# Loading the first context half and Wk first, projecting keys by batch, and turning x1 half a tile later

## The chip, the cores and the metric

The kernel runs on one core of one Trainium2 chip. The metric is device time of one execution in microseconds. The kernel before took 521.2 us (median of three runs, 520.95 to 521.23).

The core has five engines that run their own instruction lists and wait for one another on semaphores: TensorE (PE; its weight loads are PEld), VectorE (DVE), ScalarE (ACT), GpSimd (POOL) and SyncE (SP), which here only issues transfers. SP and ACT each issue transfers (DMA) into a queue of their own; POOL issues the indirect ones.

## The reference

Two layers on x of shape 2 x 512 x 256 (batch, rows, columns), all in float32. Cut to what matters here:

```
# layer 0: cross attention, 16 heads of 16, on a context of 2 x 1024 x 256
x = x + attention(layernorm(x) @ Wq.T + bq, ctx @ Wk.T + bk, ctx @ Wv.T + bv, mask0) @ Wo.T + bo
# layer 0: 8 experts, each row goes to one (argmax of a gate), times its gate
x = x + score * (gelu(layernorm(x) @ W1[e] + b1[e]) @ W2[e] + b2[e])
# layer 1: cross attention with a layer norm behind each of its projections
q = layer_norm(layernorm(x) @ Wq) ; k = layer_norm(ctx @ Wk) ; v = layer_norm(ctx @ Wv)
x = x + attention(q, k, v, mask1)
# layer 1: a shared expert, and 7 routed ones of which each row takes 2
x = x + shared(layernorm(x)) + sum_e w_e * expert_e(layernorm(x))
```

The masks in fact leave only the last 256 of the 1024 context rows of each batch; the kernel works on those and has a general way for other masks, which does not run here.

## The kernel before, in words

Rows of x lie with 128 rows on the partitions: tiles 0 to 3 are batch 0, tiles 4 to 7 batch 1, in `X`. The order of work on each engine is the order in which the code issues it to that engine.

**The start.** `sp_start` and `act_start` issue the first loads. SP's queue has, in this order, tiles 0 and 1 of x, the context of batch 0 (`load_keys0`, 256 columns of the transposed context), Wv, half of mask 0 and more. ACT's queue has the column constants `cols`, tiles 2 and 3 of x, Wk, the context of batch 1, the other half of mask 0, and Wq. `pe_start` waits for Wk and for both context halves (one semaphore `ct` for both), then makes the keys: for each of two column halves f of Wk, `projected_T` runs two matmuls of 512 columns (both batches at once) and signals `k_ps`. Each float32 matmul stands as two records in the trace. Behind that PE turns (transposes) the normalised rows of x of batch 0 (`turn4`), which wait for four `xn` signals: DVE makes the first two normalised tiles, ACT the other two. Then come the values, the queries, the counts over the mask, more queries and values, and the first scores.

On ACT the list is: presets of `KT` with two constants out of `cols` (`preset`), the copy of the first key half out of PSUM (`keys_compact(0)`, waits for the first `k_ps`), the normalised tiles 2 and 3, `keys_compact(1)`, and a copy of turned rows; then it issues transfers that spread the keys.

**The experts of layer 0.** `ffn0_pe` runs 16 tiles of 128 rows, tile i on expert i % 8. For each i PE turns the rows of the next tile (`turn_x(i + 1)`), multiplies by W1 (`up(i)`: 16 short matmul records), calls `mid(i)`, multiplies the tile before by W2 (`down(i - 1)`) and calls `beside(i)`. `half(i, "up")`, which is `first_maxima`, is called in the middle of `up(i)`. DVE copies each turned tile out of PSUM (`take_x`, `ffn0_dve`) before its own `beside`; ACT does the gelus, takes the outputs of the tile before (`take_y`), and then its own `beside`. Work of other stages is laid into these calls.

The rows of batch 0 need only experts' tiles 0 to 7, so they go on early: POOL gathers the outputs of the four tiles (`gather0`, one signal `got_t` each). In DVE's `beside(11)`, `combine` adds the four gathered tiles to X, each with its gate and each behind its own `got_t`; `statistics` then measures the four tiles (`bn_stats` x4, `bn_aggr` x4) and takes the inverse roots in a chain of short steps; DVE normalises tiles 0 and 1 (`normal_dve`), ACT tiles 2 and 3, each with a signal `x1_rows`. PE turns them in its `beside(12)` (`turn_batch("x1_0", ...)`), ACT and DVE copy them to XT in theirs, and PE's `mid(13)` multiplies them by layer 1's Wq (`project_batch("q1_0", ...)`).

Layer 1's attention, shared expert and routed tiles follow; the diff does not touch them.

Of the kernel before, what the change touches and what calls it, by code (L numbers as in the profile page):

```python
# [58 lines left out]
def build(nc, A, out):  # L59
# [4 lines left out]
    def sem(name):  # L64
        if name not in made:
            made[name] = ctx.enter_context(nc.semaphore(name))
        return made[name]
# [506 lines left out]
        return q.dma_start(dst[0:128:2, 2 * f + r, :], CP[64 * r:64 * r + 64, kind, f, :])  # L574

    def sp_start():
        sp.dma_start(X[:, 0:2, :], x_v[:, 0:2, :]).then_inc(sem("x0"), 16)
        load_keys0(sp, 0)
        sp.dma_start(WP[:, 1, :, :], A["L0_xattn_WvT"].rearrange("(k p) n -> p k n", p=128)).then_inc(sem("wp_1"), 16)
        load_mask0(sp, 0)  # L580
        sp.dma_start(X[:, 4:8, :], x_v[:, 4:8, :]).then_inc(sem("x1"), 16)
        load_rows(0)
        sp.dma_start(m1i, A["mask1"].rearrange("b (q p) n -> p (b q) n", p=128)).then_inc(sem("m1"), 16)
        sp.wait_ge(*compact(1, 0))
        spread(sp, QT[:, :, 0:512], 1, 0, 0).then_inc(sem("kt"), 16)
        spread(sp, QT[:, :, 0:512], 1, 1, 0).then_inc(sem("qt"), 16)
        sp.wait_ge(sem("counted"), 1)
        sp.dma_start(KT[ROW_MASK:128:32, :, :].rearrange("p g (b n) -> p (g b) n", n=FK),
                     mval0[0:4, :].unsqueeze(1).to_broadcast([4, NG * NB, FK])).then_inc(sem("masked"), 16)
        sp.wait_ge(*compact(1, 1))  # L590
        for r in range(2):
            spread(sp, QT[:, :, 0:512], 1, r, 1).then_inc(sem("qt"), 16)
        small_loads()
        load_proj(0, 3)
        sp.wait_ge(*compact(2, 1))
        for r in range(2):
            spread(sp, QT[:, :, 512:1024], 2, r).then_inc(sem("qt"), 16)
# [46 lines left out]
                  ).then_inc(sem("pads"), 1)  # L644

    def act_start():
        act.dma_start(cols[:, :, :], A["cols"]).then_inc(sem("col"), 16)
        act.dma_start(X[:, 2:4, :], x_v[:, 2:4, :]).then_inc(sem("x0"), 16)
        act.dma_start(WP[:, 0, :, :], A["L0_xattn_WkT"].rearrange("(k p) n -> p k n", p=128)).then_inc(sem("wp_0"), 16)
        load_keys0(act, 1)  # L650
        load_mask0(act, 1)
        act.dma_start(WP[:, 2, :, :], A["L0_xattn_WqT"].rearrange("(k p) n -> p k n", p=128)).then_inc(sem("wp_2"), 16)
# [50 lines left out]
            act.activation(mu1[:, q, :], m1i[:, q, :], ACT.Copy).then_inc(sem("mu1"), 1)  # L703

    def load_keys0(q, b):
        q.dma_start(CTf[:, :, b * FK:(b + 1) * FK], ctx_v[:, :, b, SK - FK:SK]).then_inc(sem("ct"), 16)

    def load_mask0(q, i):
        q.dma_start(m0i[:, 2 * i:2 * i + 2, :], A["mask0"].rearrange("(q p) n -> p q n", p=128)[:, 2 * i:2 * i + 2, :]
# [15 lines left out]
        return queries_turned(n // 4, n % 4, bank)  # L725

    def pe_start():
        def values_pair(j0):
            for j in (j0, j0 + 1):
                m = projected(4 + j // 2, j, 1, CTf, KCOLS[j])  # L730
            m.then_inc(sem("vals_ps"), 1)

        pe.wait_ge(sem("wp_0"), 16)
        pe.wait_ge(sem("ct"), 32)
        for f in range(2):
            projected_T(f, 0, f, CTf).then_inc(sem("k_ps"), 1)
        pe.wait_ge(sem("consts"), CONSTS)
        pe.wait_ge(*at(0, "xn", 4))
        for k in range(2):
# [368 lines left out]
    def rows_of(b):  # L1108
        return [X[:, 4 * b + t, :] for t in range(4)]

    def combine(v, b):

        for t in range(4 * b, 4 * b + 4):
# [2 lines left out]
                                     ).then_inc(*v.up())  # L1116
            yield
        dve.wait_ge(*v.now())

    def queries_begun(v):  # L1120

# [952 lines left out]
    def fast_pe():  # L2074
# [39 lines left out]

        def first_maxima(i, part):

            if (i, part) == (15, "up"):
                pe.wait_ge(*at(1, "qt", 1))
                pe.wait_ge(*at(1, "masked", 1))
                pe.wait_ge(sem("gelu"), NJ0 * 15)  # L2120
# [10 lines left out]
        def beside(i):  # L2131
# [5 lines left out]
            elif 7 <= i < 11:  # L2137
# [3 lines left out]
                else:  # L2141
                    pe.wait_ge(*at(1, "kt", i - 7))
                turned_heads(5, RB[0], i - 7).then_inc(sem("k_ps"), 1)
            elif i == 12:
                pe.wait_ge(sem("x1_rows"), 4)
                turn_batch("x1_0", rows_for(0, 0))
            elif i == 14:
                taken(6, "q1_0")
                taken(7, "q1_0")
# [77 lines left out]
    def fast_dve():  # L2227
# [34 lines left out]
        def beside(i):  # L2262
# [34 lines left out]
                    mask_keys(n)  # L2297
            elif i == 11:
                dve.wait_ge(sem("kept"), 16)
                whole(combine(v, 0))  # L2300
                whole(statistics(v, "x1_0", rows_of(0)))
                for j in range(2):
                    normal_dve("x1_0", j, OB[:, 0, j, :], X[:, j, :]).then_inc(sem("x1_rows"), 1)
            elif i == 12:
# [572 lines left out]
```

## Time and profile before

| what | us |
|---|---|
| median of three runs | 521.2 |
| the profiled execution | 523.77 |
| its span (first to last instruction) | 522.5 |
| PE busy | 490.4 (94%) |
| DVE busy | 259.0 (50%) |
| ACT busy | 201.1 (38%) |
| POOL busy | 85.8 (16%) |

Times below count from the start of the span. An engine's busy time says how much of the span it worked; the chain of waits, followed back from the last instruction, says which work the end hung on. The profile also has the granted clock of TensorE in each stretch, as a share of 2.4 GHz (1.00 or 0.50; a share in between is a stretch with some of both). "idle before, releaser" in a row's bracket is how long the engine had stood and what ended it.

### The profile page before, as it was taken

Reading aid. Unit: us, or ns where it says so; the run is one execution under the profiler, and the core shown is the slowest. Engines: PE = TensorE matmul, PEld = TensorE weight load, DVE = VectorE, ACT = ScalarE, POOL = GpSimd, SP = SyncE. Lnnn points to the kernel's source line nnn. Section 1 sums busy time; section 2 is a strip of 40 time slices with the busy share of each in tenths; the row PEclk is TensorE's granted clock in tenths of the full one; section 3 lists DMA queues with packets and bytes.
Section 4 is the critical chain, followed back from the end, with each engine's and each line's share of the span. In section 5 each row is a group of like instructions: output and inputs, shape, how many; then the busy total and the mean of one; then the engine's idle time right before and its main releaser. Section 6 shows DMA issues by size and latency. Waiting matters only on the chain.

```text
span 522.5 us, 8762 instructions
## 1 busy us (share of the span) xinstructions
PE 490.4 (94%) x3259; PEld 366.3 (70%) x3261; DVE 259.0 (50%) x776; ACT 201.1 (38%) x416; POOL 85.8 (16%) x124
## 2 busy tenths in 40 slices
PE   1999999999999989999999989998999999999995
PEld 0556555648989978655655356655999999999994
DVE  5468897664465445796669452521422222223220
ACT  2647555452537434455546622211122222222221
POOL 2235200004020300200000000073021221221222
PEclk9999999999999989999999999999999999999999
DMA  8721008996122300290000120087686766776712
GB/s 297 208 49 40 2 1 296 368 367 212 41 82 72 106 26 21 61 322 31 2 1 2 27 94 0 1 294 263 221 266 204 255 218 187 251 237 187 235 18 30
DMA packets 43383, 73.13 MB, mean 140 GB/s; under 512 B 3553, under 2 KB 33729, under 8 KB 43332
## 3 DMA queue, kind: packets, MB, share of 16 engines
q1 hardware_dynamic: 34580, 60.47, 34.3%
q0 software_dynamic: 4336, 6.75, 5.9%
q10 hardware_dynamic: 4416, 5.26, 3.2%
q8 instruction: 29, 0.48, 0.4%
q14 instruction: 22, 0.18, 0.1%
HBM read 56.35 MB, written 14.51 MB: 136 GB/s over the span
## 4 chain that ended last, share of the span: by engine, by line
PE 73%; DVE 12%; DMA 6%; issue 4%; ACT 2%; POOL 1%; ACTq 0%; SPq 0%; POOLq 0%; DVEq 0%
PE PS L1986 17%; PE PS L877 8%; PE PS L2001 8%; PE PS L1895 6%; PE PS L887 6%; PE PS L1906 4%; PE PS L908 3%; DVE W L1080 3%; PE PS L401 3%; PE PS L1768 3%; PE PS L380 3%; PE PS L1781 2%; PE PS L375 2%; DMA CT<-in_ctxT 2%; PE PS L896 2%
## 5 line engine op out<-in xcount | busy, mean ns | idle before, releaser
L1080 DVE TENSOR_REDUCE W<-PS 128x2 f32<-128x512 f32 x128 | 83.8, 687 | 34.7 <-PE PS L877 33.9
L1986 PE MATMUL PS<-PR,W 128*128 128x128 f32 x836 | 96.5, 275 | 0.0
L1986 PEld LDWEIGHTS PS<-PR,W 128*128 128x128 f32 x836 | 94.9, 192 | 0.1
L877 PE MATMUL PS<-W 32*128 32x256 f32 x512 | 83.2, 399 | 2.2 <-DVE W L1080 1.8
L887 PE MATMUL PS<-W 32*128 32x512 f32 x256 | 78.7, 638 | 0.2
L877 PEld LDWEIGHTS PS<-W 32*128 32x128 f32 x512 | 55.1, 184 | 24.8 <-issue 11.2
L2001 PE MATMUL PS<-W,PR 128*128 x228 | 52.5, 380 | 0.8 <-ACT PR L2719 0.8
L2770 POOL DMA_INDIRECT out<-PR,slots x19 | 29.7, 1564 | 131.3 <-ACT PR L2719 128.2
L1239 ACT ACTIVATE PR<-PS 128x512 f32<-128x512 f32 x64 | 35.1, 595 | 32.5 <-PE PS L887 32.4
L2001 PEld LDWEIGHTS PS<-W,PR 128*128 128x128 f32 x228 | 41.9, 190 | 6.1 <-issue 1.2
L1239 ACT ACTIVATE W<-PS 128x512 f32<-128x512 f32 x64 | 34.5, 596 | 22.1 <-PE PS L887 21.8
L2022 DVE TENSOR_TENSOR PR<-PR,PS 128x512 f32<-128x512 f32 x19 | 13.1, 689 | 58.8 <-PE PS L1986 58.8
L1895 PE MATMUL PS<-XT,W 128*128 128x512 f32 x88 | 40.1, 596 | 0.0
L887 PEld LDWEIGHTS PS<-W 32*128 32x128 f32 x256 | 24.0, 183 | 13.3 <-issue 6.6
L1768 PE MATMUL PS<-PR,W 128*128 128x128 f32 x256 | 32.6, 282 | 0.0
L1768 PEld LDWEIGHTS PS<-PR,W 128*128 128x128 f32 x256 | 31.2, 199 | 0.3 <-issue 0.3
L1781 PE MATMUL PS<-W,PR 128*128 128x256 f32 x128 | 31.0, 382 | 0.0
L1895 PEld LDWEIGHTS PS<-XT,W 128*128 128x128 f32 x88 | 16.2, 190 | 16.5 <-issue 16.1
L1906 PE MATMUL PS<-W,PR 128*128 128x256 f32 x96 | 24.4, 399 | 2.9 <-DVE PR L1940 1.9
L1812 ACT ACTIVATE PR<-PS,b1c 128x128 f32<-128x128 f32 x64 | 18.2, 368 | 22.7 <-PE PS L1768 16.3
L1906 PEld LDWEIGHTS PS<-W,PR 128*128 128x128 f32 x96 | 19.0, 201 | 11.0 <-issue 5.8
L1781 PEld LDWEIGHTS PS<-W,PR 128*128 128x128 f32 x128 | 23.0, 190 | 3.4 <-issue 1.0
(271 smaller groups left out, 586.3 us busy)
## 6 DMA issues: line engine op xcount, KB each, us to landing
W<-in_rguT SPq DMA_DIRECT2D x19, 1408.0 KB
W<-in_L_ffn_W SPq DMA_DIRECT2D x16, 512.0 KB, 9.5
W<-in_rdT SPq DMA_DIRECT2D x5, 768.0 KB, 9.5
scratch_rows<-W SPq DMA_DIRECT2D x1, 2860.0 KB
VR<-scratch_rows SPq DMA_DIRECT2D x19, 130.0 KB, 5.5
W<-in_mask SPq DMA_DIRECT2D x2, 1024.0 KB, 12.6
scratch_x<-W SPq DMA_DIRECT2D x1, 2048.0 KB, 13.9
PR<-scratch_x SPq DMA_DIRECT2D x16, 128.0 KB, 2.2
```

The costliest lines, as they stand in the source:

```text
L877: m = pe.matmul(PS[:, bank, q * FK:(q + 1) * FK], QT[r:r + 32, g, c:c + 128], KT[r:r + 32, g, b * FK:(b + 1) * FK], start=True, stop=True)
L887: pe.matmul(PS[:, bank, :], KT[r:r + 32, g, b * FK + kb * 128:b * FK + (kb + 1) * 128], QT[r:r + 32, g, 512 * b:512 * (b + 1)], start=True ...
L1080: dve.tensor_reduce(NM[:, s % 2, q:q + 2, c], PS[:, m_bank(use), :].rearrange("p (q n) -> p q n", q=2), AX, ALU.max).then_inc(sem("m_free" ...
L1239: act.activation(PX[s % 2][:, HEADS_W[k], :], PS[:, e_bank(use), :], ACT.Exp).then_inc(sem("e_free"), 1)
L1768: m = pe.matmul(PS[:, up_bank(i), j * 128:(j + 1) * 128], W[:, o:o + 128], XS0[:, i % 2, k, :], start=(k == 0), stop=(k == 1))
L1781: pe.matmul(PS[:, bk, 0:D], HT0[:, i % 2, j, :], W[:, o:o + D], start=(j == 0), stop=False)
L1812: act.activation(HT0[:, i % 2, j, :], PS[:, up_bank(i), j * 128:(j + 1) * 128], ACT.Gelu, bias=b1c[:, c:c + 1]).then_inc(sem("gelu"), 1)
L1895: m = pe.matmul(PS[:, 2 * (n % 2) + w, :], W[:, k * 2 * F1 + o:k * 2 * F1 + o + 128], XT[:, k, 512 * b:512 * b + 512], start=(k == 0), sto ...
L1906: m = pe.matmul(half(4 + t // 2, t), HS[:, n % 2, t * 128:(t + 1) * 128], W[:, o:o + D], start=(j == 0 and t % 2 == 0), stop=(j == NJ1 - 1 ...
L1986: m = pe.matmul(PS[:, bank, j * 128:(j + 1) * 128], W[:, o:o + 128], XS[:, r % 2, k, :], start=(k == 0), stop=(k == 1))
L2001: m = pe.matmul(PS[:, 6, 0:D], HT[:, r % 2, j, :], W[:, bass.ds(slot * SLOT + o, D)], start=(j == 0), stop=(j == NJ1 - 1))
L2770: ins = pool.indirect_dma_start(out, off, YO[:, r % 2, :], None, compute_op=ALU.add)
```

## The change

SP's queue starts with the context of batch 0 and has tiles 0 and 1 of x second. ACT's queue starts with Wk, then tiles 2 and 3 of x, then `cols`; the context of batch 1 stays fourth. The context halves signal two semaphores, `ct_0` and `ct_1`. The keys are made batch by batch: PE waits for `ct_0`, runs both column halves of Wk on 256 columns, waits for `ct_1`, and runs both again; `k_ps` is signalled in the second round.

In the experts of layer 0, `combined_statistics` takes each tile of batch 0 in turn: wait for its gather, add, wait for the add, `bn_stats`; `bn_aggr` and the inverse roots come behind the fourth (`deviations`). PE's turn of these rows, and its wait for `x1_rows`, go from `beside(12)` to the middle of `up(13)`.

```
     def sp_start():
+        load_keys0(sp, 0)
         sp.dma_start(X[:, 0:2, :], x_v[:, 0:2, :]).then_inc(sem("x0"), 16)
-        load_keys0(sp, 0)
...
     def act_start():
+        act.dma_start(WP[:, 0, :, :], A["L0_xattn_WkT"].rearrange("(k p) n -> p k n", p=128)).then_inc(sem("wp_0"), 16)
+        act.dma_start(X[:, 2:4, :], x_v[:, 2:4, :]).then_inc(sem("x0"), 16)
         act.dma_start(cols[:, :, :], A["cols"]).then_inc(sem("col"), 16)
-        act.dma_start(X[:, 2:4, :], x_v[:, 2:4, :]).then_inc(sem("x0"), 16)
-        act.dma_start(WP[:, 0, :, :], A["L0_xattn_WkT"].rearrange("(k p) n -> p k n", p=128)).then_inc(sem("wp_0"), 16)
         load_keys0(act, 1)
...
     def pe_start():
+        def keys_half(f, b):
+            for k in range(2):
+                m = pe.matmul(half(f, b), WP[:, 0, k, f * 128:(f + 1) * 128], CTf[:, k, b * FK:(b + 1) * FK],
+                              start=(k == 0), stop=(k == 1))
+            return m
...
         pe.wait_ge(sem("wp_0"), 16)
-        pe.wait_ge(sem("ct"), 32)
-        for f in range(2):
-            projected_T(f, 0, f, CTf).then_inc(sem("k_ps"), 1)
+        for b in range(NB):
+            pe.wait_ge(sem(f"ct_{b}"), 16)
+            for f in range(2):
+                m = keys_half(f, b)
+                if b:
+                    m.then_inc(sem("k_ps"), 1)
...
+    def combined_statistics(v):
+        for t in range(4):
+            dve.wait_ge(*got(t))
+            settle(v, dve.scalar_tensor_tensor(X[:, t, :], OB[:, 0, t, :], gw[:, 0, t:t + 1], X[:, t, :], ALU.mult, ALU.add))
+            dve.bn_stats(ST[:, COLUMN["x1_0"] + t, :], X[:, t, :]).then_inc(*v.up())
+        yield from deviations(v, "x1_0")
...
         def first_maxima(i, part):
-            if (i, part) == (15, "up"):
+            if (i, part) == (13, "up"):
+                pe.wait_ge(sem("x1_rows"), 4)
+                turn_batch("x1_0", rows_for(0, 0))
+            elif (i, part) == (15, "up"):
...
-            elif i == 12:
-                pe.wait_ge(sem("x1_rows"), 4)
-                turn_batch("x1_0", rows_for(0, 0))
...
             elif i == 11:
                 dve.wait_ge(sem("kept"), 16)
-                whole(combine(v, 0))
-                whole(statistics(v, "x1_0", rows_of(0)))
+                whole(combined_statistics(v))
```

How the order moves. First, the head of PE's list (CT is the context, WP the weights, PS is PSUM), before:

```order
L380 MATMUL PS<-CT,WP 128x512 [waits barrier_Pool_Activation_PE_DVE_SP_release,ct,wp_0]
L380 MATMUL PS<-CT,WP 128x512 x3
L375 MATMUL PS<-ident,PR 128x128 [waits xn,consts]
L375 MATMUL PS<-ident,PR 128x128 x7
L401 MATMUL PS<-WP,CT 128x256 [waits wp_1]
```

and after:

```order
L730 MATMUL PS<-CT,WP 128x256 [waits barrier_Pool_Activation_PE_DVE_SP_release,ct_0,wp_0]
L730 MATMUL PS<-CT,WP 128x256 x3
L730 MATMUL PS<-CT,WP 128x256 [waits ct_1]
L730 MATMUL PS<-CT,WP 128x256 x3
L375 MATMUL PS<-ident,PR 128x128 [waits xn,consts]
L375 MATMUL PS<-ident,PR 128x128 x7
```

Four matmuls of 512 columns behind one wait became two groups of four of 256 columns, each behind its own context half.

Second, PE's list around experts' tiles 12 and 13 (L1783 is the last matmul of `down(11)`, L1754 `turn_x(14)`, L1768 `up(13)`, L375 the turn of x1, L401 `project_batch`), before:

```order
L1783 MATMUL PS<-W,onesb 128x256
L375 MATMUL PS<-ident,W 128x128 [waits free7,free6,x1_rows]
L375 MATMUL PS<-ident,W 128x128 x7
L1754 MATMUL PS<-ident,PR 128x128 [waits xs_ready,xl2]
L1754 MATMUL PS<-ident,PR 128x128
L1768 MATMUL PS<-PR,W 128x128 [waits gelu,xs_ready]
L1768 MATMUL PS<-PR,W 128x128 x7
L401 MATMUL PS<-WP,XT 128x256 [waits free6,free7,wp_2]
```

and after (L1800, L1771 and L1785 are L1783, L1754 and L1768 of before):

```order
L1800 MATMUL PS<-W,onesb 128x256
L1771 MATMUL PS<-ident,PR 128x128 [waits xs_ready,xl2]
L1771 MATMUL PS<-ident,PR 128x128
L1785 MATMUL PS<-PR,W 128x128 [waits gelu,xs_ready]
L1785 MATMUL PS<-PR,W 128x128 x3
L375 MATMUL PS<-ident,W 128x128 [waits free7,free6,x1_rows]
L375 MATMUL PS<-ident,W 128x128 x7
L1785 MATMUL PS<-PR,W 128x128 x4
L401 MATMUL PS<-WP,XT 128x256 [waits free6,free7,wp_2]
```

The turn now stands behind `turn_x(14)` and half of `up(13)`, and half of `up(13)` stands between it and the projection.

Third, DVE's list in its `beside(11)` (the gathered outputs are in W, their gates in gw), before:

```order
L1115 SCALAR_TENSOR_TENSOR X<-W,gw,X 128x256 [waits got_1]
L1115 SCALAR_TENSOR_TENSOR X<-W,gw,X 128x256 [waits got_2]
L1115 SCALAR_TENSOR_TENSOR X<-W,gw,X 128x256 [waits got_3]
L433 BN_STATS ST<-X 128x6 [waits dve_fast]
L433 BN_STATS ST<-X 128x6 x3
L437 BN_AGGR MV<-ST 128x2 [waits dve_fast]
```

and after:

```order
L1133 SCALAR_TENSOR_TENSOR X<-W,gw,X 128x256 [waits got_2]
L1134 BN_STATS ST<-X 128x6 [waits dve_fast]
L1133 SCALAR_TENSOR_TENSOR X<-W,gw,X 128x256 [waits got_3]
L1134 BN_STATS ST<-X 128x6 [waits dve_fast]
L1160 BN_AGGR MV<-ST 128x2 [waits dve_fast]
```

Before, the four `BN_STATS` stood behind the fourth add; now one stands behind each add, and only one behind the last gather.

## Rows read from the trace of the kernel before

**Rows 1.** The page, chain that ended last, by engine.

```profile
PE 73%; DVE 12%; DMA 6%; issue 4%; ACT 2%; POOL 1%; ACTq 0%; SPq 0%; POOLq 0%; DVEq 0%
```

**Rows 2.** Timeline, first issues on ACT's queue: start us, us, engine, line.

```profile
0.82 0.44 ACTq L647 DMA_DIRECT2D cols<-in_cols  x1
...
2.29 0.49 ACTq L706 DMA_DIRECT2D CT<-in_ctxT  x1
...
3.33 0.76 ACTq L652 DMA_DIRECT2D WP<-in_L_xattn_WqT  x1
```

**Rows 3.** Transfers of the first 40 us: queue, KB each, us to landing.

```profile
X<-in_x ACTq DMA_DIRECT2D x1, 256.0 KB, 4.6
CT<-in_ctxT SPq DMA_DIRECT2D x1, 256.0 KB, 4.9
WP<-in_L_xattn_WkT ACTq DMA_DIRECT2D x1, 256.0 KB, 6.3
...
CT<-in_ctxT ACTq DMA_DIRECT2D x1, 256.0 KB, 8.6
WP<-in_L_xattn_WqT ACTq DMA_DIRECT2D x1, 256.0 KB, 12.9
```

**Rows 4.** Timeline of the engines from 4 to 18 us.

```profile
4.18 1.28 ACT L687 ACT_TABLE_LOAD   x1 [4.18 <-DMA cols<-in_cols]
...
5.48 2.19 ACT L687 ACTIVATE W<-W,cols 128x1024 f32<-128x1024 f32 x2
5.97 1.41 DVE L433 BATCH_NORM_STATS2 ST<-X 128x6 f32<-128x256 f32 x4 [3.58 <-DMA X<-in_x]
...
10.28 0.73 DVE L468 TENSOR_SCALAR PR<-X,MV,NW 128x256 f32<-128x256 f32 x2
...
10.98 6.40 PE L380 MATMUL PS<-CT,WP 128*128 128x512 f32 x8 [10.98 <-DMA CT<-in_ctxT]
...
14.77 0.69 ACT L692 ACTIVATE W<-PS,cols 128x512 f32<-128x512 f32 x1 [7.11 <-PE PS L380]
15.36 1.08 ACT L472 ACTIVATE PR<-X,NW 128x256 f32<-128x256 f32 x2
```

**Rows 5.** The chain in order of time: start us, us, what.

```profile
17.38 0.87 PE PS L375 x8
...
26.98 1.14 PE PS L877 x8
```

**Rows 6.** Line L380, PE, to 30 us: ns min/median/max, first and last start.

```profile
L380 PE MATMUL PS<-CT,WP x8: 593/1061/1193, 11.0 to 16.8; 128*128 128x512 f32 x8
```

**Rows 7.** Timeline from 180 to 192 us.

```profile
180.60 1.95 PE L1768 MATMUL PS<-PR,W 128*128 128x128 f32 x16
...
181.07 1.41 DVE L433 BATCH_NORM_STATS2 ST<-X 128x6 f32<-128x256 f32 x4
...
184.12 0.27 PE L1783 MATMUL PS<-W,onesb 128*128 128x256 bf16 x1
...
185.37 1.09 ACT L472 ACTIVATE W<-X,NW 128x256 f32<-128x256 f32 x2 [4.40 <-DVE NW L446]
185.37 0.73 DVE L468 TENSOR_SCALAR W<-X,MV,NW 128x256 f32<-128x256 f32 x2
186.02 0.41 DVE L1824 COPY PR<-PS 128x256 f32<-128x256 f32 x1
186.37 1.12 ACT L1812 ACTIVATE PR<-PS,b1c 128x128 f32<-128x128 f32 x4
...
186.51 1.42 PE L375 MATMUL PS<-ident,W 128*128 128x128 f32 x8 [2.12 <-ACT W L472]
...
188.15 3.11 PE L1768 MATMUL PS<-PR,W 128*128 128x128 f32 x16
...
191.09 3.62 PE L401 MATMUL PS<-WP,XT 128*128 128x256 f32 x16
```

**Rows 8.** PE by stretches: us, PE busy (x), granted clock, DMA share, GB/s.

```profile
188.00:189.00 1.00, 1.00 (x6) 0.50 0.36 122
```

More of the change, by code:

```diff
@@ L705, in load_keys0 @@
     def load_keys0(q, b):
-        q.dma_start(CTf[:, :, b * FK:(b + 1) * FK], ctx_v[:, :, b, SK - FK:SK]).then_inc(sem("ct"), 16)
+        q.dma_start(CTf[:, :, b * FK:(b + 1) * FK], ctx_v[:, :, b, SK - FK:SK]).then_inc(sem(f"ct_{b}"), 16)
     def load_mask0(q, i):
```

## The prediction

> **What bounds the kernel now.** I read the chain of waits first: the reader is to see that it lies on PE for 73% of the span [rows 1]. So PE's pauses are what a change can win, and I took the timelines where PE stands. Two such places are touched. At the start PE stands until 10.98, and the bracket of its first row names the context as what ended it [rows 4]; from there the chain is PE alone, the turn of x at 17.38 and the first scores at 26.98 [rows 5]. In the experts of layer 0 the last matmul of tile 11 ends at 184.12 + 0.27 = 184.39, and the next begins at 186.51, after ACT's normalised rows [rows 7]. That pause costs twice: in 188 to 189 the granted clock is 0.50, the lower of the two levels, 1.2 GHz [rows 8], and the 16 records of an `up` that took 1.95 at 180.60 take 3.11 at 188.15 [rows 7]. The start too is at the lower rate: the keys' records have a median of 1061 ns and a shortest of 593, and the shortest is what the rate at the end of that stretch allows [rows 6].
>
> **Part 1, the loads and the keys.** The transfers first. The second context half keeps the fourth place on ACT's queue, with the same three transfers ahead of it. Before, it was issued at 2.29 and landed 8.6 later, at 10.9 [rows 2, 3]. Its large forerunners start one issue earlier, 0.44 [rows 2], so I take 10.5, with 10.0 and 10.9 as ends. Wk goes to the head: the first large transfer on that queue took 4.6 [rows 3], from 0.82 [rows 2] that is 5.4. The first context half took 4.9 as the second on SP's queue [rows 3] and now leads it, so it is no later than Wk. PE can start at about 5.4.
>
> The work of the keys does not change: the 6.40 us [rows 4] become two halves of 3.2. The first, 5.4 to 8.6, lies in time in which PE stood anyway and is free. The second runs from 10.5 to 13.7. But PE's next work waits for four normalised tiles, and two of them stand on ACT behind the copy of the first key half. Before, that copy began 14.77 - 10.98 = 3.8 after the first matmul, 3.2 of it the matmuls of f = 0 [rows 4]. Now the f = 0 matmuls of the second half take 1.6, so it begins at 10.5 + 1.6 + 0.6 = 12.7; the two tiles end 15.36 + 1.08 - 14.77 = 1.7 later [rows 4], at 14.4. So the turn begins at 14.4 in place of 17.38, 3.0 earlier, and ACT, not PE, ends that last wait.
>
> What must stay hidden: x's second transfer on ACT lands at about 1.3 + 6.3 = 7.6 (as Wk did from that place in the queue [rows 3]) in place of just under 5.97; DVE's chain from there to its normalised tiles takes 10.28 + 0.73 - 5.97 = 5.0 [rows 4], to 12.6, with 1.8 to spare. `cols` comes third, so ACT's table load and presets (1.28 + 2.19 [rows 4]) run from about 8 to 11.5, with 1.2 to spare before 12.7. Wq lands at 3.33 + 12.9 = 16.2 [rows 2, 3], and the queries behind turn and values want it at 17 or later.
>
> The clock takes some back. In the keys' row only the record that starts at 16.8 is at full rate [rows 6], so the clock rose some 5 us after the first matmul. With the second half beginning at 10.5 I expect it at about 15.6: the turn, 0.87 at full rate, runs its first 1.2 us at half rate and loses 0.6. That leaves 2.4. The ends: if the early half raises the clock, the second half takes 1.6, and the turn begins 0.8 earlier: 3.8. If the clock stays low through turn and values too (0.87, and about twice that), 2.6 are lost: 0.4. I take 2.4, as the rise measured from the start of unbroken work is the only one that a row shows.
>
> The Trainium skill says in "TensorE: Matmul & The Clock Gate", Part 1, that "the default state is throttled, and activity releases the throttle". By that rule the pause that the change puts between the halves speaks against it; taken strictly it gives the lower end, a total of 518.0.
>
> Nothing behind the start hangs on absolute time that I can see: PE runs without a pause from 17.38 to 26.98 [rows 5], and later loads are issued behind signals of this chain. So what is won at the start should stay won.
>
> **Part 2, x1's rows.** One add and one `bn_stats` behind each gather: three of the four `bn_stats` move into the waits for gathers. Four take 1.41 [rows 7], three 1.06. The steps behind are the same instructions, so the normalised tiles end at 186.46 - 1.06 = 185.4 on ACT, and DVE's copy of tile 13's rows, which stands behind its own two, ends at 186.43 - 1.06 = 185.4 [rows 7]. The extra wait behind each add costs nothing but in the fourth, where the add was waited for before, too.
>
> PE no longer meets `x1_rows` first, but its new first step, `turn_x(14)`, needs the PSUM bank that this very copy on DVE clears. So the moved turn hides nothing of the wait: PE stands from 184.39 to 185.4, 1.0 in place of 2.1. Then follow the two small transposes (0.2, two of eight that take 0.87 [rows 5]), half an `up` (0.9), the turn (0.87), the other half (0.9): the projection begins at 185.4 + 2.9 = 188.3. Before, it began at 191.09 [rows 7]: 2.8 earlier. Of this 1.1 is the shorter pause and 1.7 the stretch at 0.50 clock, if 1.0 us of standing leaves the clock up; the trace has none of that length here, so the bound is 1.1 without it, and 3.0 if the pause shrinks a little more. I take 2.8, as the pause halves.
>
> What is late next is the copy of the turned rows to XT, now with only half an `up` for cover. On ACT it stands behind four gelus (1.12 [rows 7]) that end at 186.5, so it meets the turn's first four at 187.0, and takes about 0.69, as another 128 x 512 copy did [rows 4]; DVE's, behind the second four, ends at 188.1. Cover of 0.2 remains; gone, it costs at most that copy, 0.7.
>
> **Sum.** 2.4 + 2.8 = 5.2. The profiled execution took 523.77 with a span of 522.5, so it would take 518.6; the median of the runs is 2.6 below it, and I subtract the same 5.2 from 521.2: 516.0.
>
> **Rivals.**
> - *The clock stays low through turn and values at the start.* For it: the keys are now in two pieces with some 2 us between. Against: the second piece, turn and values follow one another. Part 1 is 0.4: 518.0. Chance 0.15.
> - *The clock falls in the second place all the same.* For it: PE still stands 1.0 us. Against: that is half. Part 2 is 1.1: 521.2 - 2.4 - 1.1 = 517.7. Chance 0.12.
> - *The early half raises the clock for the second.* Part 1 is 3.8: 514.6. For it: 3.2 us of matmuls in one stretch; against: before, it rose only some 5 us after the first matmul [rows 6]. Chance 0.10.
> - *The start does not do what it says*: Wk and the first half land little before the second, since both queues now lead with a large transfer and share the same engines. Then only 2.8 is won, 518.4. Against: the 4.6 and 4.9 of [rows 3]. Chance 0.05.
> - *The clock falls or is spared at another pause*, as all later pauses shift: 1.7 either way on 516.0, 517.7 or 514.3. Chance 0.05.
> - *Slower:* the broken start keeps the clock at the lower level not only through turn and values but to the first scores. The work from 17.38 to 26.98, 9.6 us [rows 5], then takes 19.2 from 14.4, so the scores begin at 33.6, 6.6 later than before; with 2.8 won later that is 525.0. It decides from where the low stretch eats more than 3.0 + 2.8, that is when it lasts past 14.4 + 11.6 = 26.0. Chance 0.03.
>
> **How the numbers follow.** The forecast has 0.50, with 514.7 to 517.3 as its own range (the landing 0.5 either way, the rise of the clock 0.6). 514.0 to 518.6 takes in all cases but the slower one and the tails, about 8 in 10. A measurement of this kernel can tell about 0.2%, 1.0 us, from no change. Every case but the slower one is below 520.2; for mixtures of the poor ends (0.4 + 1.1 with a pause's 1.7 lost elsewhere) I give 0.05 to the same. Faster 0.92, same 0.05, slower 0.03.
>
> **What would show it.** The first matmul near 5.4 and the fifth near 10.5; the copy of the first key half on ACT near 12.7 and the turn near 14.4; the first scores near 24.6. PE's bracket ahead of `turn_x(14)` near 1.0 with DVE's copy named, no granted clock of 0.50 in the 5 us behind, and from the end of tile 11 to the projection 3.9 in place of 6.7. It is wrong if the second context half lands past 11, if x's rows come past 9.5, if the projection waits for XT, or if either clock behaves as in the rivals.

## The result: 2.8 us faster, where 5.2 were forecast

| | median us (runs) | range of the runs | ratio to before, 95% interval | span of the profiled execution |
|---|---|---|---|---|
| before | 521.21 (20) | 518.92 to 527.88 | 1 | 522.5 |
| after | 518.43 (20) | 516.75 to 521.75 | 0.9954 [0.9936, 0.9972] | 517.5 |

The medians differ by 2.8 us; the ratio says 2.4, with 1.5 to 3.3 as its interval. The forecast was 516.0. The ratio is worked out from the fast runs alone and need not be that of the two medians. The forecast was for the median; the two profiled executions differ by 523.77 - 518.8 = 5.0, nearly what the sum had, and the 518.6 that the prediction named for the profiled execution is nearly what that of after took. So the question is not where the gain went in the trace, but why the trace of before promised more than the median could give.

**The start, after.** The timeline from 4 to 26 us (start us, us, engine, line); it answers to [rows 4, 5]:

```profile
5.82 3.78 PE L730 MATMUL PS<-CT,WP 128*128 128x256 f32 x8 [5.82 <-DMA WP<-in_L_xattn_WkT]
...
8.17 1.28 ACT L687 ACT_TABLE_LOAD   x1 [8.17 <-DMA cols<-in_cols]
...
11.34 1.99 PE L730 MATMUL PS<-CT,WP 128*128 128x256 f32 x8 [1.73 <-DMA CT<-in_ctxT]
12.50 0.69 ACT L692 ACTIVATE W<-PS,cols 128x512 f32<-128x512 f32 x1 [0.85 <-PE PS L730]
13.09 1.08 ACT L472 ACTIVATE PR<-X,NW 128x256 f32<-128x256 f32 x2
...
14.32 1.06 PE L375 MATMUL PS<-ident,PR 128*128 128x128 f32 x8 [0.99 <-ACT PR L472]
...
24.14 1.14 PE L886 MATMUL PS<-W 32*128 32x256 f32 x8
```

The wait of 10.98 for the context has become 5.82 for Wk and 1.73 between the halves. The turn stands at 14.32 in place of 17.22 in the same view (17.38 is its place in the chain [rows 5]), the first scores at 24.14 in place of 26.98: 2.84 earlier. The second context half did not land earlier, though; its transfer (us to landing, issue at 2.39) against [rows 3]:

```profile
WP<-in_L_xattn_WkT ACTq DMA_DIRECT2D x1, 256.0 KB, 5.0
CT<-in_ctxT SPq DMA_DIRECT2D x1, 256.0 KB, 4.6
...
CT<-in_ctxT ACTq DMA_DIRECT2D x1, 256.0 KB, 8.9
```

**x1's rows, after.** DVE's rows from 174 to 183 us, and below them PE's from 181 to 189, answering to [rows 7]:

```profile
174.88 0.48 DVE L1133 SCALAR_TENSOR_TENSOR X<-W,gw,X 128x256 f32<-128x256 f32 x1
175.39 0.43 DVE L1134 BATCH_NORM_STATS2 ST<-X 128x6 f32<-128x256 f32 x1
...
177.43 0.47 DVE L1133 SCALAR_TENSOR_TENSOR X<-W,gw,X 128x256 f32<-128x256 f32 x1
177.93 0.43 DVE L1134 BATCH_NORM_STATS2 ST<-X 128x6 f32<-128x256 f32 x1
...
181.25 0.73 DVE L468 TENSOR_SCALAR W<-X,MV,NW 128x256 f32<-128x256 f32 x2
181.90 0.41 DVE L1841 COPY PR<-PS 128x256 f32<-128x256 f32 x1
```

```profile
181.16 0.27 PE L1800 MATMUL PS<-W,onesb 128*128 128x256 bf16 x1
182.46 0.41 PE L1771 MATMUL PS<-ident,PR 128*128 128x128 f32 x2 [1.03 <-DVE PR L1841]
182.71 1.06 PE L1785 MATMUL PS<-PR,W 128*128 128x128 f32 x8
183.60 1.04 PE L375 MATMUL PS<-ident,W 128*128 128x128 f32 x8
184.47 1.06 PE L1785 MATMUL PS<-PR,W 128*128 128x128 f32 x8
185.58 3.69 PE L401 MATMUL PS<-WP,XT 128*128 128x256 f32 x16
```

The pause is 1.03, and DVE's copy of tile 13's rows ends it. From the end of tile 11 (181.16 + 0.27 = 181.43) to the projection it takes 4.15 in place of 6.70. No bracket stands at DVE's adds: no gather was waited for. In before, the fourth add waited 1.60, and a stretch at half clock followed. Both differences are in this pair of executions; the experiments ask in how many others.

### The profile page after: what moved, and what is told of

Same layout as the page of the kernel before. It is cut to its first block, busy times and chain, and to the rows that moved or that the text cites. A ratio compares the mean times of both kernels' runs of the same rounds, so it can differ in the third digit from the quotient of the medians.

```text
span 517.5 us, 8778 instructions
## 1 busy us (share of the span) xinstructions
PE 488.7 (94%) x3267; PEld 366.0 (71%) x3269; DVE 258.7 (50%) x776; ACT 201.4 (39%) x416; POOL 85.2 (16%) x124
## 4 chain that ended last, share of the span: by engine, by line
PE 77%; DVE 11%; DMA 5%; ACT 2%; issue 2%; POOL 1%; another core or an unknown queue 1%; ACTq 0%; SPq 0%; POOLq 0%; DVEq 0%
PE PS L2003 17%; PE PS L2018 9%; PE PS L886 8%; PE PS L1912 6%; PE PS L896 6%; PE PS L1785 4%; PE PS L1798 4%; PE PS L1923 4%; PE PS L917 3%; PE PS L401 3%; DVE W L1089 3%; PE PS L375 2%; DMA CT<-in_ctxT 2%; PE PS L905 2%; PE PS L380 1%
## 5 line engine op out<-in xcount | busy, mean ns | idle before, releaser
L1785 PE MATMUL PS<-PR,W 128*128 128x128 f32 x256 | 31.6, 275 | 0.0
L1785 PEld LDWEIGHTS PS<-PR,W 128*128 128x128 f32 x256 | 30.0, 192 | 0.3 <-issue 0.3
## 6 DMA issues: line engine op xcount, KB each, us to landing
W<-in_rdT SPq DMA_DIRECT2D x5, 768.0 KB, 11.1
```

What stands on the lines that cost most here:

```text
L1785: m = pe.matmul(PS[:, up_bank(i), j * 128:(j + 1) * 128], W[:, o:o + 128], XS0[:, i % 2, k, :], start=(k == 0), stop=(k == 1))
```

## Experiments

Twelve kernels ran, in three groups of four. A time is set against runs of before on the same chip; before's medians there are 519.21 for experiments 1 to 4, 520.46 for 5 to 8 and 521.03 for 9 to 12. The chain of steps is read from each kernel's one profiled execution, and a table behind the experiments gathers them.

**1. Before itself, again.** No edit.

> The kernel before, unchanged, once more: for the mean granted clock of each of its executions and for a second profile. Theory A (the profiled execution was not a typical one: its stretch at half clock behind x1's rows, 1.7 us, is missing from most executions): the median stays 521.2, the mean clock of most executions is above that execution's 0.993, and the second profile may well show the first matmuls behind x1's rows at full clock. Theory B (the stretch is there in most executions, and the start gives less than the trace says): most executions have a mean clock of 0.993 or less.

Measured: 519.4 us, ratio 1.0002 [0.9969, 1.0034]; its profiled span is 517.9, 4.6 less than that of the first profile of before. PE at x1's rows in this execution, and the busy time of PE, PEld, DVE, ACT and POOL, the granted clock, the DMA share and GB/s in the stretch of [rows 8]:

```profile
182.82 0.27 PE L1783 MATMUL PS<-W,onesb 128*128 128x256 bf16 x1
185.22 1.09 PE L375 MATMUL PS<-ident,W 128*128 128x128 f32 x8 [2.13 <-ACT W L472]
...
186.37 1.95 PE L1768 MATMUL PS<-PR,W 128*128 128x128 f32 x16
188.15 3.62 PE L401 MATMUL PS<-WP,XT 128*128 128x256 f32 x16
```

```profile
188.00:189.00 1.00, 1.00 (x7) 0.92 (x7) 0.00 (x0) 0.64 (x3) 0.00 (x0) 1.00 0.44 124
```

The pause is the same, 2.13 against 2.12, but the `up` behind it takes 1.95 and not 3.11 [rows 7], and the clock is at 1.00, where the first profile of before has 0.50 [rows 8]. So the same program with the same pause loses the 1.7 us in one execution and not in the next. Of the twelve executions 8 have a mean granted clock above the 0.993 of the first profile, as theory A had it; a mean does not say where the clock fell.

**2. The start alone.** Loads and keys as in after, x1's rows as in before.

> The start of the change alone (load order, keys by batch); x1's rows as before. Theory A: the start gives in the median what the two traces show, 26.98 - 24.14 = 2.8 at the first scores, or somewhat less where the clock rises later: 518.4 to 519.0. Theory B: it gives 0.8 or less: 520.4 or more.

Measured: 517.46 us, ratio 0.9961 [0.9923, 0.9999]: 2.0 us, with 0 to 4.0. In its profile the keys, and a stretch far behind them:

```profile
5.33 3.50 PE L730 MATMUL PS<-CT,WP 128*128 128x256 f32 x8 [5.33 <-DMA WP<-in_L_xattn_WkT]
11.02 3.03 PE L730 MATMUL PS<-CT,WP 128*128 128x256 f32 x8 [2.19 <-DMA CT<-in_ctxT]
...
14.19 1.57 PE L375 MATMUL PS<-ident,PR 128*128 128x128 f32 x8
```

```profile
12.00:13.00 1.00, 1.00 (x4) 0.74 (x4) 0.96 (x5) 0.62 (x2) 0.00 (x0) 0.50 1.03 391
...
254.00:268.00 14.00, 14.00 (x63) 7.20 (x61) 5.64 (x10) 2.95 (x5) 0.00 (x0) 0.51 0.00 1
```

Here the second half ran at the lower rate, 3.03 in place of 1.99: behind the pause of 2.19 between the halves the granted clock was at 0.50. The first scores came at 24.52. In layer 1's attention the clock stayed at half for 14 us, 6.8 us of loss at a place that the change does not touch: that is why one profile's span (520.5) says nothing of this kernel's median.

**3. x1's rows alone.** The statistics and the turn as in after, the start as in before.

> x1's rows alone (added and measured in turn, the turn half a tile later); the start as before. Theory A: only the shorter pause counts, some 1.0, for the clock is mostly not lost before either: 520.0 to 520.4. Theory B: 2.5, as between the two traces: 518.7.

Measured: 518.49 us, ratio 1.0013 [0.9973, 1.0053]: between 1.4 faster and 2.8 slower. The 2.8 that the prediction gave this part lies outside, whatever the start does. The pause in its profile is 0.73:

```profile
184.44 0.41 PE L1762 MATMUL PS<-ident,PR 128*128 128x128 f32 x2 [0.73 <-DVE PR L1832]
```

**4. The pause filled.** Before, with eight matmuls that nobody reads ahead of the turn of x1, so that PE works on in the pause:

```diff
             elif i == 12:
+                pe.wait_ge(*at(1, "kt", 4))
+                for _ in range(8):
+                    pe.matmul(PS[:, 5, :], onesb[:, :], BS[:, 0:512], start=True, stop=True)
                 pe.wait_ge(sem("x1_rows"), 4)
```

> The kernel before, with eight idle matmuls of 128x512 bf16 (some 1.7 us at full clock, into a bank that nobody reads then) ahead of PE's wait for x1's rows, so that PE stands only 0.4 us there and the clock has no reason to fall. All else as before. Theory A: the clock is lost in few executions, so filling wins at most 0.5: 520.7 to 521.4. Theory B: it wins the 1.7 of the profiled execution: 519.5.

Measured: 519.25 us, ratio 1.0001 [0.9973, 1.0029]. If most executions lost 1.7 us behind this pause, filling it would have won them, and the interval reaches only to 1.4. But in its profile the eight matmuls end at 186.5, behind the last of ACT's normalised rows (185.9), so some 0.4 of what filling might save it gives back itself, and the 1.3 that would be left are just inside the interval. So this run does not settle it; it points in the same direction as the first experiment.

**5. The statistics alone.** Before, with `combined_statistics` in the place of `combine` and `statistics`:

```diff
-                whole(combine(v, 0))
-                whole(statistics(v, "x1_0", rows_of(0)))
+                whole(combined_statistics(v))
```

> Before, with only the statistics of x1's rows taken in turn behind each add; the turn stays ahead of tile 13, behind both halves of x1_rows. Theory A (the typical gain of the second place is the 1.06 us of three bn_stats, and nothing of a clock stretch): the pause ahead of the turn is 2.1 - 1.06 = 1.0 to 1.1 in place of 2.1, from the end of tile 11 to the projection it takes 5.06 - 1.06 = 4.0, and the median is about 1.0 below before: ratio 0.998. Theory B (a clock stretch is behind that pause in most executions and goes with it): 2.8 below before, ratio 0.9946. Theory C (the statistics gain nothing, since DVE's gathers end the chain anyway): the pause stays 2.1.

Measured: 521.04 us, ratio 0.9988 [0.9956, 1.0019]. Theory B's 0.9946 is outside; theory A's 0.998 is inside, and so is no gain at all. The profile has the shortest pause of all the kernels that have one at this place:

```profile
184.22 1.09 PE L375 MATMUL PS<-ident,W 128*128 128x128 f32 x8 [0.66 <-ACT W L472]
```

**6. The turn alone.** Before, with the turn of x1 moved between the halves of `up(13)`:

```diff
-            if (i, part) == (15, "up"):
+            if (i, part) == (13, "up"):
+                pe.wait_ge(sem("x1_rows"), 4)
+                turn_batch("x1_0", rows_for(0, 0))
+            elif (i, part) == (15, "up"):
...
-            elif i == 12:
-                pe.wait_ge(sem("x1_rows"), 4)
-                turn_batch("x1_0", rows_for(0, 0))
```

> Before, with only the turn of x1's rows moved half a tile later (between the halves of tile 13's up); the statistics stay behind all four adds. Theory A (PE's new first step there needs the bank that DVE's copy of tile 13's rows clears, and that copy stands behind the normalised tiles, so the move hides nothing): the pause is 2.0 to 2.2 again, now ahead of the small transposes, DVE's copy named in place of ACT's normalised tile; from tile 11's end to the projection 5.0 to 5.1; ratio 1.000. Rival: the half tile ahead hides some of the wait: the pause is 1.2 or less and the projection 0.9 earlier, ratio 0.998.

Measured: 520.92 us, ratio 0.9998 [0.9972, 1.0023]. The pause is 0.88, not the 2.0 to 2.2 that my theory gave. The theory named the right releaser and the wrong time; DVE's rows show why:

```profile
177.25 1.66 DVE L1115 SCALAR_TENSOR_TENSOR X<-W,gw,X 128x256 f32<-128x256 f32 x4
...
183.26 0.73 DVE L468 TENSOR_SCALAR W<-X,MV,NW 128x256 f32<-128x256 f32 x2
183.91 0.42 DVE L1824 COPY PR<-PS 128x256 f32<-128x256 f32 x1
```

The four adds are one group without a wait: all gathers had landed. In the first profile of before the third and the fourth add read as in the first two of these lines, in the second one (experiment 1) as in the last two:

```profile
178.47 0.48 DVE L1115 SCALAR_TENSOR_TENSOR X<-W,gw,X 128x256 f32<-128x256 f32 x1 [0.29 <-DMA W<-scratch_y,posm]
180.55 0.48 DVE L1115 SCALAR_TENSOR_TENSOR X<-W,gw,X 128x256 f32<-128x256 f32 x1 [1.60 <-DMA W<-scratch_y,posm]
...
177.18 0.49 DVE L1115 SCALAR_TENSOR_TENSOR X<-W,gw,X 128x256 f32<-128x256 f32 x1 [0.30 <-DMA W<-scratch_y,posm]
179.26 0.48 DVE L1115 SCALAR_TENSOR_TENSOR X<-W,gw,X 128x256 f32<-128x256 f32 x1 [1.59 <-DMA W<-scratch_y,posm]
```

So both profiles of before waited 1.89 for gathers, and this one, whose edit stands behind the adds, did not wait; experiment 4, whose edit stands behind them too, waited 1.04. The wait is not the same in every execution of this code, but it is not a thing of the first profile alone.

**7. Tile 13's copy first.** After, with DVE's copy of tile 13's rows ahead of the deviations, behind the fourth `bn_stats` (and no longer behind `beside(11)`):

```diff
     def combined_statistics(v):
...
+        takes["x"](13)
         yield from deviations(v, "x1_0")
```

> After, with DVE's copy of tile 13's rows ahead of the deviations of x1's statistics, behind the fourth bn_stats. Theory A (that copy alone holds PE's pause of 1.0 there): PE's small transposes and half an up run without a pause; the pause shrinks to what then stands ahead of the turn, the normalised tiles (some 0.4 later for the copy ahead of them on DVE, covered by 0.2 + 0.9 of PE work): 0 to 0.4 in place of 1.0. The projection is 0.6 to 1.0 earlier than in after: ratio to before 0.9935 where after has 0.9954. Rival: the wait only moves to the normalised tiles, ahead of the turn, as long as before: 0 gained, ratio 0.9954.

Measured: 517.29 us, ratio 0.9949 [0.9922, 0.9977]. PE has no pause left here:

```profile
181.38 0.27 PE L1801 MATMUL PS<-W,onesb 128*128 128x256 bf16 x1
181.49 0.38 PE L1772 MATMUL PS<-ident,PR 128*128 128x128 f32 x2
...
182.62 1.09 PE L375 MATMUL PS<-ident,W 128*128 128x128 f32 x8
...
184.81 3.69 PE L401 MATMUL PS<-WP,XT 128*128 128x256 f32 x16 [0.20 <-issue]
```

From the end of tile 11 to the projection it is 184.81 - 181.65 = 3.16, 1.0 less than in after. The time by itself does not tell this kernel from after; the trace does.

**8. The clock raised early.** After, with idle matmuls ahead of Wk and between the halves:

```diff
+        def idle(n):
+            for _ in range(n):
+                pe.matmul(PS[:, 7, :].rearrange("p (a n) -> p a n", a=4), onesb[:, :],
+                          onesb[:, :].unsqueeze(1).to_broadcast([128, 4, 128]), start=True, stop=True)
+        pe.wait_ge(sem("consts"), 2)
+        idle(9)
         pe.wait_ge(sem("wp_0"), 16)
         for b in range(NB):
+            if b:
+                idle(10)
             pe.wait_ge(sem(f"ct_{b}"), 16)
```

> After, with nine idle matmuls of 512 columns ahead of the wait for Wk and ten between the two halves of the keys, into a bank that is not yet used, so that PE works without a gap from the constants on. Theory A (the granted clock at the start rises with PE's work and not at a set time; both halves' matmuls at full rate are 1.6 us): the first half takes about 2 in place of 3.8, the second 1.6 to 2.0 as in after, since that ran at full rate there already; the turn is where it was or at most 0.3 earlier: ratio to before 0.995. Theory B (the second half runs at the lower rate in most executions, as it did with the start alone, where it took 3.0): the median is 0.5 to 1.0 below after, ratio 0.993. Rival: the idle matmuls delay the second half behind the context's landing: turn up to 1 later, ratio 0.997.

Measured: 517.45 us, ratio 0.9944 [0.9921, 0.9966]. The halves:

```profile
5.32 2.20 PE L730 MATMUL PS<-CT,WP 128*128 128x256 f32 x8
...
11.11 1.99 PE L730 MATMUL PS<-CT,WP 128*128 128x256 f32 x8 [1.43 <-DMA CT<-in_ctxT]
```

The first half takes 2.20 in place of 3.78 (2.93 in experiment 11, with the same idle matmuls), with matmuls ahead of it and nothing else different: the clock rises with PE's work. At the start the rate is read from such times: the view's granted clock is 1.00 from 6 to 9 us in after as well, where the records take twice as long. The Trainium skill says that work raises it, too ("activity releases the throttle", "TensorE: Matmul & The Clock Gate", Part 1), and the 3.78 against 2.20 agrees. The idle matmuls win little, since the second half waits for the context until 11.1 anyway. The turn is at 14.09 against 14.32.

**9. The loads alone.** Before, with the new order of the loads; PE waits for both halves and projects the keys in one piece.

```diff
         pe.wait_ge(sem("wp_0"), 16)
-        pe.wait_ge(sem("ct"), 32)
+        for b in range(NB):
+            pe.wait_ge(sem(f"ct_{b}"), 16)
         for f in range(2):
             projected_T(f, 0, f, CTf).then_inc(sem("k_ps"), 1)
```

> Before, with only the loads in their new places; PE waits for both context halves and then projects the keys in one piece, as before. Theory A (the new places alone give nothing, since the second context half, which ended PE's wait before, lands at 11.0 to 11.4 in every profile, as it did before): the keys begin at about 11.0 to 11.3, take about 6.4, the turn of x begins at 17.3 to 17.7 and the first scores near 26.9; ratio 0.999 to 1.001. Rival (Wk and the first half at the head bring the second half in earlier, as the forecast of 10.5 said): keys 0.5 earlier, ratio 0.999, first scores 26.4.

Measured: 522.51 us, ratio 1.0026 [0.9993, 1.0059]: between 0.4 won and 3.1 lost.

```profile
11.05 6.63 PE L380 MATMUL PS<-CT,WP 128*128 128x512 f32 x8 [11.05 <-DMA CT<-in_ctxT]
17.52 1.04 PE L375 MATMUL PS<-ident,PR 128*128 128x128 f32 x8
```

The second context half lands where it landed before, and the first scores come at 27.33. The step that said "one issue earlier, so 10.5" is refuted by this row and by the 11.34 of after.

**10. The keys' halves alone.** Before, with the loads in their old order and the keys by batch halves:

```diff
-        pe.wait_ge(sem("ct"), 32)
-        for f in range(2):
-            projected_T(f, 0, f, CTf).then_inc(sem("k_ps"), 1)
+        for b in range(NB):
+            pe.wait_ge(sem(f"ct_{b}"), 16)
+            for f in range(2):
+                m = keys_half(f, b)
+                if b:
+                    m.then_inc(sem("k_ps"), 1)
```

> Before, with only the keys projected by batch halves; all loads in their old places, so Wk is third on ACT's queue (landed after 6.3 from its issue at 1.7, near 8.0) and the first context half second on SP's (4.9). Theory A (what is won is the first half's matmuls in the time ahead of the second half's landing): the first half begins near 8.0 to 8.7 and takes 3.2 to 3.8, so it ends only 0.5 to 1.5 behind the landing of the second at 10.9; the turn is at 15.3 to 15.8 in place of 17.4, the first scores near 25.3: two thirds of the start's 2.4, ratio 0.997. Rival (without the loads nothing is won): first scores near 26.9, ratio 1.000.

Measured: 518.49 us, ratio 0.9938 [0.9905, 0.9971]. Keys and turn:

```profile
8.30 6.13 PE L730 MATMUL PS<-CT,WP 128*128 128x256 f32 x16 [8.30 <-DMA WP<-in_L_xattn_WkT]
15.42 1.06 PE L375 MATMUL PS<-ident,PR 128*128 128x128 f32 x8 [0.98 <-ACT PR L472]
```

Wk's landing lets the first half begin at 8.30, the second follows without a pause, and the turn is at 15.42. The first scores come at 25.23. So the halves carry some 1.7 us of the start, and the new order of the loads, worth nothing by itself, adds some 0.9 to them, as it lets the first half end before the second one's data come. The interval reaches from 1.5 to 5.0; that the halves alone would be as good as the whole change is not what the traces say.

**11. Tile 13's copy first and the clock raised early, together.** The edits of 7 and 8.

> After, with both: DVE's copy of tile 13's rows ahead of the deviations, and idle matmuls ahead of Wk and between the halves of the keys. If the two add: first scores at 23.9 to 24.2 (idle matmuls bring the rise of the clock ahead of the second half, which some profiles of after's start have at the lower rate), no pause of PE between the end of tile 11 and the projection, 3.2 from the one to the other; ratio to before 0.9925 (3.9 less). If each saves only what the other one does (the places lie on different chains, so I give it little): ratio 0.9945. If idle matmuls at the start bring the lower clock elsewhere: ratio 0.996.

Measured: 516.88 us, ratio 0.9904 [0.9871, 0.9938]; the best of all. First scores at 23.80, no pause at x1's rows:

```profile
180.72 0.38 PE L1781 MATMUL PS<-ident,PR 128*128 128x128 f32 x2
...
183.81 3.69 PE L401 MATMUL PS<-WP,XT 128*128 128x256 f32 x16
```

On this chip after has 0.9937 (next), so what it wins over after is 1.7 us by the ratios, with overlapping intervals, and some 1.2 by the traces (0.1 at the start, 1.1 at x1's rows). That it beats before is shown, that it beats after is likely.

**12. After itself, beside these.** No edit.

> After itself, unchanged, beside the three others on one chip. Theory A (its gain is 2.4 at the start and 0.4 to 1.0 at x1's rows): ratio 0.9940 to 0.9955; first scores 24.1 to 24.8; at the end of tile 11 a pause of 0.7 to 1.0 ahead of the small transposes, with DVE's copy named, and 4.1 to 4.2 from the end of tile 11 to the projection. Theory B (the forecast as made, 5.2 in the typical execution): ratio 0.9900.

Measured: 518.87 us, ratio 0.9937 [0.9906, 0.9968]: 3.3 us, with 1.7 to 4.9. The forecast's 0.9900 is outside. First scores at 23.93; at x1's rows a pause of 0.92:

```profile
181.64 0.41 PE L1771 MATMUL PS<-ident,PR 128*128 128x128 f32 x2 [0.92 <-DVE PR L1841]
```

**The steps at x1's rows, all profiles together** (eight idle matmuls fill the pause in experiment 4; worked out from each one's timeline; us; the normalising is DVE's first of two, against the end of tile 11):

| kernel | adds' wait for gathers | DVE: copy of tile 12 to normalising | normalising behind tile 11's end | PE's pause | tile 11's end to projection |
|---|---|---|---|---|---|
| before | 1.89 | 7.99 | +0.98 | 2.12 | 6.70 (half clock) |
| before again (1) | 1.89 | 8.00 | +0.99 | 2.13 | 5.06 |
| start alone (2) | 1.01 | 7.03 | +0.02 | 1.16 | 4.10 |
| pause filled (4) | 1.04 | 7.05 | +0.04 | filled | 4.44 |
| keys' halves alone (10) | 0.63 | 6.64 | -0.07 | 1.07 | 4.01 |
| loads alone (9) | none | 5.93 | +0.03 | 1.17 | 4.11 |
| turn alone (6) | none | 5.94 | -0.33 | 0.88 | 4.03 |
| statistics alone (5) | none | 6.30 | -0.48 | 0.66 | 3.60 |
| x1's rows alone (3) | 0.19 | 6.57 | -0.48 | 0.73 | 3.85 |
| after | none | 6.29 | -0.18 | 1.03 | 4.15 |
| after again (12) | none | 6.29 | -0.29 | 0.92 | 4.04 |
| clock raised early (8) | none | 6.29 | -0.21 | 1.00 | 4.12 |
| copy first (7) | none | 6.49 | -0.17 | none | 3.16 |
| copy first, clock early (11) | none | 7.00 | -0.39 | none | 2.92 |

Three things are read from it. With the old statistics the DVE chain is 5.94 plus about what the adds wait for the gathers, 0 to 1.89. With the statistics in turn it is 6.30 where nothing is waited for: 0.36 longer, since each add is waited out before its `bn_stats` follows. So taking them in turn gains only where the old order would wait more than 0.36 for gathers. And the moved turn costs: between normalising and projection 4.33 pass with it (after, x1's rows alone) and 4.08 without (statistics alone; before again 4.07), as PE waits for DVE's copy behind the norms, until that copy is put first.

One thing the table leaves out. Its second time begins with DVE's copy of tile 12, and that copy itself stands 0.4 behind the beginning of PE's transposes of that tile in before, but 0.7 to 1.8 behind it in all but one of the kernels with "none" (1.8 in experiment 6). There the adds also came later, so "none" does not mean that the gathers were that much earlier. What held the copy is not known.

## Why the prediction was wrong, step by step

*The loads.* First matmul near 5.4: 5.82 and 5.45 in the two profiles of after. x's rows at 7.6: 7.34. `cols` at about 8: 8.17. These held. Second context half at 10.5: missed, 11.34 and 11.12, past the 11 that the prediction had named as a sign of being wrong.

*The keys.* The second half was to take 3.2; it took 1.99 in the two profiles of after, and 3.03 and 3.42 in those of experiments 2 and 7. The copy on ACT, forecast at 12.7, came at 12.50: a late landing and a faster half made up for each other. Neither was foreseen.

*The turn.* 14.4 was forecast, 14.32 and 14.10 measured, held up by ACT's second normalised row (0.99) as the working said. The 0.6 of clock behind it was not lost in after: the turn ran at full rate and the scores came at 24.14 and 23.93 in place of 24.6. In experiments 2 and 7, with the same start, the second half ran at the lower rate, and the scores came 0.4 to 0.9 later than in after (24.52 and 24.79). Over the four profiles with this start and no idle matmuls (24.14, 23.93, 24.52, 24.79) the mean is 24.35; over the six with the old start (before and experiments 1, 3 to 6) it is 26.90. So the start gives 2.5, where 2.4 was forecast. That the size came out owes something to luck, by the two misses that made up for each other. The lower end of 0.4, by the strict reading of the clock rule, appeared in none.

*x1's rows.* The pause of 1.0 with DVE's copy as its end, and 3.9 to the projection, were forecast; 1.03 and 4.15 were found. What failed is the step that turned this into a gain: **"Of this 1.1 is the shorter pause and 1.7 the stretch at 0.50 clock"**, and with it the sum's last sentence, that the same 5.2 comes off the median. Experiment 3 shows it for the two terms together: by its interval at most 1.4 of the 2.8 are there.

The 1.7 stood in one of the five profiles with the old code at this place (before and experiments 1, 2, 9, 10), though its pause, 2.1, was there in two, both of before. So it is the term that was mis-sized: the price of one execution was taken for that of all.

The 1.1 is there against both profiles of before: behind tile 11 the second of them, without the fall of the clock, needs 5.06 to the projection, and after 4.15 and 4.04. It is not there against the other three, where the adds waited 1.01, 0.63 and not at all for gathers and the old code needed 4.0 to 4.1, as much as the new. The mean of the five is 4.80, without the one at half clock 4.32; the mean of the four profiles of the new code (3, 8, after twice) is 4.04. By these means this part gives 0.3 to 0.8 in place of 2.8, and 1.0 if before mostly waits for its gathers as in its two profiles; how often it does stays open.

Two prices were also too low. The wait behind each add was put at nothing but in the fourth, and costs 0.36; from the end of DVE's copy of tile 13 to the projection 2.9 were forecast, and 3.3 passed in both profiles of after.

*The sum.* 2.5 + 0.3 to 1.0 = 2.8 to 3.5, against 2.8 by the medians (2.4 by the ratio, 1.5 to 3.3) and 3.3 (1.7 to 4.9) beside the last group of experiments. A warning was in the working: the profiled execution was 523.77 - 521.2 = 2.6 above the median, and 1.7 of clock is a large part of that. The late gathers are not shown to be the rest, as the second profile of before has them too, in an execution of 519.15 where the median is 519.4. The spans of the two differ by 4.6: 1.3 until tile 11's end, 1.6 at x1's rows, and the rest behind the projection, where the first profile lost 1.7 to a second fall of the clock at 364 to 368 that the other has not.

*The rivals.* None came true as a whole. The nearest in time, that the start does not do what it says (518.4), has the start and the second part the wrong way round: Wk let PE begin 5.5 us ahead of the second context half (5.82 and 11.34), and it was the second part that gave little. For the fall of the clock in the second place (517.7) the 1.1 is near the size of that part, for the wrong reason: the clock did not fall there, neither after nor, mostly, before. The condition of the third, that the early half raises the clock for the second, did hold in both profiles of after (1.99), but the late landing took its 0.8 back. That 518.43 lies inside the widest range, 514.0 to 518.6, is luck: the cases that widened it are not what happened.

## What to carry to other kernels

A profile is one execution. Before a stall is priced from it, ask whether it is above the median of the runs, and by which of its rows: a wait for a transfer, or a stretch at the lower clock, may be of that execution alone, and can't be taken off the median in full. A second profile of the unchanged kernel tells a part of this for the price of one run: here it showed the fall of the clock gone, but the gathers as late as in the first. And a step that is moved behind other work gains only if nothing else is waited for in its new place: here the order on DVE (tile 13's copy behind the norms) held PE, and in the traces moving that copy gave 1.0 us where moving the turn cost 0.25.

## What the runs showed of the hardware

The granted clock falls at different places in different executions. Each fall cost 1.7 us, or twice that (experiments 3, 5 and 11), or in one case 6.8 (2). Falls were found at 187 to 191 (before), 12 to 15 (2), 30 to 34 (10), 31 to 35 (4), 222 to 233 in five kernels, 254 to 268 (2), and at about 357 to 368 in seven. In the last place all fourteen profiles have a pause of PE, and its length goes with the fall, though not strictly: of the nine profiles in which it is 1.91 to 1.98 seven have the fall, of the five in which it is 1.13 to 1.82 none. In the profile of after it reads:

```profile
357.88 3.41 PE L1923 MATMUL PS<-W,PR 128*128 128x256 f32 x8 [1.94 <-DVE PR L1957]
```

But elsewhere no such pause stands ahead of a fall: in the 20 us ahead of the 14 us at half rate of experiment 2, PE was busy for 18.77, and the longest wait of it that has a releaser is 0.6 (the same view, then the waits: us in total, times, longest):

```profile
234.00:254.00 20.00, 18.77 (x132) 10.51 (x133) 13.82 (x41) 12.79 (x23) 0.22 (x2) 1.00 0.01 1
```

```profile
PE PS L886 <- DVE W L1089: 0.6, 1, 0.6
```

The Trainium skill ("TensorE: Matmul & The Clock Gate", "Why this matters for your kernels") names idle gaps of PE between bursts of matmuls as what lowers the clock in the middle of a kernel. The falls at 357 to 368 stand behind such a gap, though one shorter than those that the page names; the one of experiment 2 does not, and the measurement decides: here the clock fell without such a gap. What caused that fall stays open.
